# Local attention with scores by row halves, stationary values, and softmax sums sent through DRAM

### Which function is being tuned?

```python
h = shift_token(x)
q, k, v = split(h @ wqkv, 3)                  # 8 heads of 64
q, k = l2norm(q) * qs, l2norm(k) * ksc
q, k = rotary_xpos(q, k)
# windows of 128 tokens; a window looks at itself and at the one before
sim  = einsum('bhwid,bhwjd->bhwij', bq * 8.0, look_around(bk))   # 128 x 256
sim  = where((i < j) | (i > j + 128) | (j == -1), -max, sim)
attn = softmax(sim, -1)
o    = einsum('bhwij,bhwjd->bhwid', attn, look_around(bv))
x    = x + o @ wo
```

### What does the change do?

- Scores: k is stored once, without zeros, and each head is a product of 64 rows; two pairs of heads form one group with one signal.
- Values: v is the stationary operand and the transposed probabilities stream; the result has head dimensions on partitions and tokens along the row, so the transposes of o and their copy are gone. All four pairs come at the end of a tile, in one group.
- Inverted sums lie with tokens on partitions, and are needed along the row. They are written to DRAM transposed (1,024 single elements), and read back in two loads, each spread over 64 partitions. VectorE multiplies with them in the next tile, behind the masking.
- The factor 8 on q moves into the squares' scale and the floor; the sine products are one operation of two; x is transposed a tile earlier.

Of the two functions `tile` below, the first is VectorE's, the second TensorE's.

```diff
+                def spread(t, u, pair):
+                    wait(sp, inv_done, t)
+                    wait(sp, oT_done, t - 2)
+                    sp.dma_start(inv_rows[u].rearrange("h q -> q h"), inv_total[u][:, :], allow_slow_non_contiguous=True).then_inc(inv_stored[u], DMA)
+                    sp.wait_ge(inv_stored[u], (pair + 1) * DMA)
+                    for j in (0, 1):
+                        rows = inv_rows[u].rearrange("(o p j) q -> j o p q", o=1, j=2)[j]
+                        sp.dma_start(inv_wide[u][j * HEAD_DIM:(j + 1) * HEAD_DIM, :, :],
+                                     rows.to_broadcast([HEAD_DIM, PAIRS, P])).then_inc(inv_spread[u], DMA)
+
+                def step(t, u):
+                    reload(t, u)
+                    store(t - 1, 1 - u)
+                    load_res(t + 1, 1 - u)
...
                 def turned_k(t, u):
                     wait(dve, kT_ps, t)
                     wait(dve, s_ps, t - 1)
-                    for j in (0, 1):
-                        half = slice(j * HEAD_DIM, (j + 1) * HEAD_DIM)
-                        dve.tensor_copy(kT[half, :, j, u, :], ps_T[half, 1, :, :]).then_inc(kT_sb.sem, 1)
+                    dve.tensor_copy(kT[:, :, u, :], ps_T[:, 0, :, :]).then_inc(kT_sb.sem, 1)
...
+                def scale_o(t, u, pair):
+                    dve.wait_ge(inv_spread[u], (pair + 1) * 2 * DMA)
+                    wait(dve, pv_done, t)
+                    wait(dve, y_ps, t - 1)
+                    dve.tensor_tensor(oT[:, :, :], ps_o[:, :, :], inv_wide[u][:, :, :], ALU.mult).then_inc(oT_done.sem, 1)
...
                 def tile(t, u, i, more):
                     which = 2 if first(t) else u
-                    mask_pair(t, u, i, 0, which)
-                    mask_pair(t, u, i, 1, which)
-                    mask_pair(t, u, i, 2, which)
+                    mask_pair(t, u, 0, which)
+                    mask_pair(t, u, 1, which)
+                    mask_pair(t, u, 2, which)
+                    mask_pair(t, u, 3, which)
+                    if not first(t):
+                        scale_o(t - 1, 1 - u, i + u - 1)
+                    if more:
+                        rotate(t + 1, 1 - u, 0)
+                    if more:
+                        norms(t + 1)
                     if not first(t):
                         add_residual(t - 1, 1 - u, i + u - 1)
-                    mask_pair(t, u, i, 3, which)
-                    if more:
-                        rotate(t + 1, 1 - u, 0)
-                    if more:
-                        norms(t + 1)
                     if more:
                         rotate(t + 1, 1 - u, 1)
                         normalise_k(t + 1, 1 - u)
-                    wait(dve, exp_done, t)
-                    dve.reciprocal(inv_total[:, :], total[:, :]).then_inc(inv_done.sem, 1)
+                    invert_total(t, u)
                     if more:
                         turned_k(t + 1, 1 - u)
-                    wait(dve, inv_done, t)
-                    wait(dve, pv_done, t)
-                    wait(dve, oT_ps, t - 1)
-                    dve.tensor_tensor(o[:, :].rearrange("p (h d) -> p h d", h=HEADS),
-                                      ps_o[:, :].rearrange("p (h d) -> p h d", h=HEADS),
-                                      inv_total[:, :].unsqueeze(2).to_broadcast([P, HEADS, HEAD_DIM]), ALU.mult)\
-                        .then_inc(o_done.sem, 1)
...
-                    pe.matmul(ps_s[:, p % 2, :, :].rearrange("q j k -> q (j k)"), qT[:, p, :],
-                              kT[:, p, :, :, :].rearrange("d j a k -> d (j a k)"), start=True, stop=True)\
-                        .then_inc(s_ps.sem, 1)
+                    for p in (2 * b, 2 * b + 1):
+                        for j in (0, 1):
+                            half = slice(j * HEAD_DIM, (j + 1) * HEAD_DIM)
+                            mm = pe.matmul(ps_s[:, j, p % 2, :], qT[half, p, :],
+                                           kT[half, p, :, :].rearrange("d a k -> d (a k)"), start=True, stop=True)
+                    mm.then_inc(s_ps.sem, 1)
...
+                def values(t):
+                    wait(pe, v_sb, t)
+                    wait(pe, oT_done, t - 1)
+                    for p in range(PAIRS):
+                        wait(pe, pT_sb, t, p + 1)
                         for a in (0, 1):
-                            mm = pe.matmul(ps_o[:, cols], pT[:, p % 2, 2 * j + a, :], v[:, a, cols],
-                                           start=(a == 0), stop=(a == 1))
+                            for j in (0, 1):
+                                h = 2 * p + j
+                                mm = pe.matmul(ps_o[j * HEAD_DIM:(j + 1) * HEAD_DIM, p, :], v[:, a, h * HEAD_DIM:(h + 1) * HEAD_DIM],
+                                               pT[:, p, 2 * j + a, :], start=(a == 0), stop=(a == 1))
                     mm.then_inc(pv_done.sem, 1)
...
                 def tile(t, u, i, more):
                     wait(pe, qT_sb, t)
                     wait(pe, kT_sb, t)
                     scores(t, 0)
+                    if more:
+                        project(t + 1, 1 - u, 0)
                     scores(t, 1)
-                    if not first(t):
-                        turn_o(t - 1)
-                    scores(t, 2)
-                    if more:
-                        turn_x(t + 1, 1 - u, i + u)
-                    if not first(t):
-                        project_out(t - 1)
-                    pT_pair(t, 0, more)
-                    scores(t, 3)
-                    if more:
-                        project_qk(t + 1)
-                    pT_pair(t, 1, more)
-                    values(t, 0)
+                    if more:
+                        project(t + 1, 1 - u, 1)
+                    pT_pair(t, 0, more)
+                    pT_pair(t, 1, more)
+                    if not first(t):
+                        project_out(t - 1)
                     pT_pair(t, 2, more)
-                    values(t, 1)
                     if more:
-                        project_v(t + 1)
-                    if more:
+                        project_v(t + 1, 1 - u)
                         turn_q(t + 1)
                     pT_pair(t, 3, more)
+                    if more and not before_last(t):
+                        turn_x(t + 2, u, i + 1)
+                    values(t)
                     if more:
                         turn_k(t + 1)
-                    values(t, 2)
-                    values(t, 3)
```

More of the change, by code:

```diff
@@ L143, in window_attention @@
         spare = s.sbuf("spare", [P, 2])
[L144 to L148, removed]
+        total = [s.sbuf(f"total{u}", [P, HEADS]) for u in (0, 1)]
+        inv_total = [s.sbuf(f"inv_total{u}", [P, HEADS]) for u in (0, 1)]
+        inv_wide = [s.sbuf(f"inv_wide{u}", [P, PAIRS, P]) for u in (0, 1)]
+        pT = s.sbuf("pT", [P, PAIRS, 4, P])
+        oT = s.sbuf("oT", [P, PAIRS, P])
         y = [s.sbuf(f"y{u}", [P, DIM]) for u in (0, 1)]
@@ L161, in window_attention @@
         y_stored = [s.sem(f"y_stored{u}") for u in (0, 1)]
+        inv_stored = [s.sem(f"inv_stored{u}") for u in (0, 1)]
+        inv_spread = [s.sem(f"inv_spread{u}") for u in (0, 1)]
         c = lambda name, n=1: s.count(name, n)
@@ L164, in window_attention, with before_last @@
         rot_ready, squared, normed2 = c("rot_ready"), c("squared", 2), c("normed2")
[L165 to L170, removed]
+        norm_floor, norm_inv = c("norm_floor"), c("norm_inv", 2)
+        cos_done, sin_done, turned_done, k_done = c("cos_done", 2), c("sin_done", 2), c("turned_done", 2), c("k_done")
+        qT_ps, kT_ps, qT_sb, kT_sb = c("qT_ps"), c("kT_ps"), c("qT_sb"), c("kT_sb")
+        s_ps, s_masked, bias_done = c("s_ps", 2), c("s_masked", HEADS), c("bias_done", PAIRS)
+        exp_done, pT_ps, pT_sb, pv_done = c("exp_done", HEADS), c("pT_ps", PAIRS), c("pT_sb", PAIRS), c("pv_done")
+        inv_done, oT_done = c("inv_done"), c("oT_done")
         y_ps, y_done = c("y_ps"), c("y_done")
+        def before_last(t):
+            return isinstance(t, int) and t == TILES - 2
         with nc.Block() as block:
@@ L185, in load_res, with store, reload @@
                     sp.dma_start(x_res[u][:, :], x_in[bass.ds(t * P + 1, P), :]).then_inc(res_loaded[u], DMA)
+                def store(t, u):
+                    wait(sp, y_done, t)
+                    sp.dma_start(x_out[bass.ds(t * P + 1, P), :], y[u][:, :]).then_inc(y_stored[u], DMA)
+                def reload(t, u):
+                    wait(sp, hT_ps, t)
+                    wait(sp, rot_ready, t)
+                    load(t + 2, u)
                 for u in (0, 1):
@@ L198, in _ @@
                     prefetch(sp)
[L200 to L212, removed]
+                reload(0, 0)
+                def spread(t, u, pair):
[11 more added lines that the diff above has]
+                    load_res(t + 1, 1 - u)
+                spread(0, 0, 0)
+                with sp.Fori(0, TILES // 2 - 2) as i:
```

(150 more changed lines are left out.)

76 lines of the change are left out of this document (25 added, 51 removed).

### What does the profiler show before the change?

The page is one execution under the profiler, slowest core; times in us unless marked ns, Lnnn a source line. Parts: engine busy times, 40 slices in busy tenths (PEclk is TensorE's granted clock), DMA queues, the critical chain, the costliest instruction groups (busy, mean ns, idle before and its releaser), DMA issues. The chain is left out here.

```text
span 3444.9 us, 60426 instructions
## 1 busy us (share of the span) xinstructions
PE 2983.1 (87%) x19560; PEld 2145.8 (62%) x19561; DVE 1872.1 (54%) x4730; ACT 1147.5 (33%) x2530; POOL 647.9 (19%) x674
## 2 busy tenths in 40 slices
PE   4867766799999648998899999979989999997998
PEld 1456655799999636666566666635546666664554
DVE  4766664311111269998577777622337777774343
ACT  1530022122222133333455555511125555553111
POOL 0000020122222113333222122110112122211221
PEclk9989986699999879999899999989989999998999
DMA  1049954255555531110211101011111111111111
GB/s 69 25 136 318 314 169 150 102 179 179 180 181 182 179 119 32 33 36 28 65 31 34 34 27 34 26 62 46 31 58 35 34 31 31 34 34 40 54 53 34
DMA packets 195725, 296.30 MB, mean 86 GB/s; under 512 B 18058, under 2 KB 137635, under 8 KB 195494
## 3 DMA queue, kind: packets, MB, share of 16 engines
q1 hardware_dynamic: 171292, 238.25, 21.3%
q10 hardware_dynamic: 17418, 37.76, 3.3%
q0 software_dynamic: 6912, 18.88, 1.8%
HBM read 254.26 MB, written 40.57 MB: 86 GB/s over the span
## 5 line engine op out<-in xcount | busy, mean ns | idle before, releaser
L238 POOL TENSOR_TENSOR win_inv_norm<-win_norm,win_minus_half 128x8 f32<-128x8 f32 x128 | 215.3, 1700 | 886.2 <-DVE win_norm L360 886.2
L280 ACT ACTIVATE win_probs<-win_masked,win_bias,win_q_gain 128x256 f32<-128x256 f32 x512 | 303.8, 598 | 8.5 <-issue 8.5
L509 PE MATMUL win_ps_s<-win_kT,win_qT 128*128 128x512 f32 x512 | 262.0, 615 | 24.9 <-DVE win_kT L377 19.7
L2294 PEld LDWEIGHTS expert_ps_h<-expert_xT,expert_w_up 128*128 128x128 f32 x2304 | 270.8, 193 | 5.5 <-issue 1.9
L2294 PE MATMUL expert_ps_h<-expert_xT,expert_w_up 128*128 128x128 f32 x2304 | 271.4, 276 | 1.3 <-DVE expert_xT L2258 0.7
L2313 PE MATMUL expert_ps_y<-first_low,expert_hT 128*128 x1152 | 260.4, 379 | 0.0
L538 PE MATMUL win_ps_o<-win_v,win_pT 128*128 128x64 f32 x2048 | 249.9, 270 | 0.0
L538 PEld LDWEIGHTS win_ps_o<-win_v,win_pT 128*128 128x128 f32 x2048 | 243.9, 192 | 0.0
L458 PE MATMUL win_ps_qk<-last_w_qkv,win_hT 128*128 128x512 f32 x512 | 235.7, 604 | 1.1 <-issue 1.1
L387 DVE CUSTOM_DVE_ANT_0 win_masked<-win_ps_s,win_mask 128x256 f32<-128x256 f32 x512 | 196.5, 421 | 63.2 <-issue 62.6
L2313 PEld LDWEIGHTS expert_ps_y<-first_low,expert_hT 128*128 128x128 f32 x1152 | 213.3, 190 | 26.1
(11 more groups left out here) (263 smaller groups left out, 5396.8 us busy)
## 6 DMA issues: line engine op xcount, KB each, us to landing
expert_w_up<-expert_up SPq DMA_DIRECT2D x72, 1024.0 KB, 5.0
first_low<-taps_by_start SPq DMA_DIRECT2D x64, 576.0 KB, 5.7
first_low<-taps_by_start ACTq DMA_DIRECT2D x64, 576.0 KB, 5.9
first_low<-expert_down SPq DMA_DIRECT2D x8, 1024.0 KB
first_low<-out_rows SPq DMA_DIRECT2D x16, 512.0 KB, 8.9
win_rot<-rotary SPq DMA_DIRECT2D x64, 128.0 KB, 2.1
inner<-win_y SPq DMA_DIRECT2D x64, 128.0 KB, 1.7
ffn_x<-inner SPq DMA_DIRECT2D x16, 512.0 KB, 4.5
```

What stands on the lines that cost most here:

```text
L238: pool.tensor_tensor(inv_norm[:, a, :], norm2[:, a, :], minus_half[:, :], ALU.pow)\
L280: act.activation(probs[:, p % 2, j, :], masked[:, p % 2, j, :], ACT.Exp, bias=bias[:, p, j:j + 1], scale=q_gain[u][:, h:h + 1], accum_out= ...
L509: pe.matmul(ps_s[:, p % 2, :, :].rearrange("q j k -> q (j k)"), qT[:, p, :], kT[:, p, :, :, :].rearrange("d j a k -> d (j a k)"), start=Tr ...
L2294: mm = pe.matmul(ps_h[:, u, n, f * P:(f + 1) * P], w_up[u][:, k, cols], xT[u][:, k, :], start=(k == 0), stop=(k == KT - 1))
```

### What were the times without the change?

| | before |
|---|---|
| time, median of 3 runs | 3439.22 us |
| the profiled execution's own time | 3446.7 us |
| its span | 3444.9 us |
| TensorE busy (share of the span) | 2983.1 us (87%) |
| VectorE busy | 1872.1 us (54%) |
| ScalarE busy | 1147.5 us (33%) |
| GpSimd busy | 647.9 us (19%) |
| values of the two layers, first to last | 1669.7 to 3136.1 us, with the first layer's feed-forward between |
| VectorE, product or sum over 128x512 | 0.69 us each |
| VectorE, sum of squares / masking of one head / addition of the residual | 1.21 / 0.42 / 0.43 us |
| VectorE, q_gain | 0.68 us |
| GpSimd, one power of 128x8 | 1.69 us |

### What was predicted before the run?

The prediction took the loop through DRAM (about 9 us plus 7.6 us of VectorE, 16.6 us) to bound the tile, just above VectorE's 15.7 us. At 16.7 us, 1.5 us off 64 tiles is 96 us: 3343 us, range 3270 to 3475.

### Did it help?

The edit cost 9.5% of the run time.

The changed kernel takes 3769.71 us (median of 4 runs, 3759.94 to 3770.3), the kernel before 3441.56 us beside it: a ratio of 1.0947 (95% interval 1.0924 to 1.0969). It is 328 us slower, or 5.1 us for each of the 64 tiles.

The account below looks back on a forecast made before the run.

Parts of the forecast that it names:

- The halves overlap on TensorE, and TensorE then stops setting the tile: TensorE in window-attention tiles: 64-row score halves and 64-column value weights overlap, 1.7 us less each; VectorE then sets the period.
- The inversion of one tile, the round trip, and VectorE's work up to the next inversion form a loop: Between tiles: about 9 us through DRAM plus 7.6 us of VectorE from scaling to next inversion, 16.6 us asked.
- The round trip takes about 9 us: Inverted sums through DRAM: 4.4 us for 1,024 four-byte packets, about 2 to land, 2.5 for the two loads.
- VectorE's order asks 15.7 us, so the change brings 1.5 us a tile: VectorE per tile: operations fall from 14.4 to about 12.1 us, plus about 3.5 us of waits; 1.5 us off each tile.
- The savings that the prediction names: VectorE's operations per tile: one k copy for two, no gain, one sine product for two; 14.4 to about 12.1 us.
- Its 8.6 us for 20 passes of 512 columns at 0.44 us: TensorE in one tile of the kernel before: scores and projections, 20 passes at about 0.44 us, 8.6 us.
- The strongest way to a slower kernel is a longer round trip, which both engines wait out: DRAM round trip of 12 us instead of 9, VectorE and TensorE waiting: 19.6 us a tile, 3525 us; chance of slower 0.26.
- A slower TensorE clock as the cause: Rival from a follow-up, not the prediction: new order and lower TensorE clock cost the time, about 3490 us without DRAM; no chance given.

### Why was the prediction wrong?

It forecast 3343 us, 3% faster; the kernel takes 3769.71 us, 9.5% slower. The main cause is the write of the inverted sums as 1,024 single elements, in a loop that every tile goes round: with the same 4 KB written as 128 runs of 32 bytes (so that the values are divided by other tokens' sums) the kernel took 3419.21 us, 350 us less.

- *"The halves overlap on TensorE, and TensorE then stops setting the tile": the first part right, the second only for the changed kernel.* 32 passes of 128 columns with 64-column weights run in 1.97 us, and 8 score passes of 256 columns in 1.14 us; 16 value passes alone took 1.90 us before. That is about half the time a pass for the values, with twice the columns; at the 0.44 us that the prediction read for 512 columns, the 32 passes would take 3.5 us and the 8 score passes 1.8 us. TensorE is busy 17.7 of 24 us in a stretch of the new kernel. In the fastest run, without transport and with the residual added before the norms, it is busy 90% of 2700 to 2900 us, so there it nearly fills the tile again. The Trainium skill, TensorEngine Tiling (Array Packing), section Key Properties, says that different tiles of the array can load weights and multiply in parallel; the trace agrees, with 32 passes in 1.97 us.
- *"The inversion of one tile, the round trip, and VectorE's work up to the next inversion form a loop": right, and it sets the tile.* Its parts in one tile, 0.22 + 11.50 + 4.44 + 7.83 us, add up to the 23.99 us from one inversion to the next. With the transposed write made twice, the write took 7.2 us more and the tile 7.4.
- *"The round trip takes about 9 us": the step that failed.* It took about 15 us, and 16 in the tile shown. The write was put at 6.4 us: 4.4 for packets at 69 ns, the mean of the main queue, and 2 to land. It took 10.8 (median of the 64 tiles). The mean packet of that queue carries 1.4 KB and these carry 4 bytes, and the mechanism differs too: the 1,040 packets occupied the 16 engines for 0.5 us on average and were over within 2 us of the issue, and the loads were released some 9 us later. What passes in between stays open. The loads were put at 2.5 us from a contiguous 128 KB load that lands in 2.1 us. They land in 3.7, and the scaling started 4.4 us after their issue (both medians). Made twice, the transposed write cost 7.4 us more a tile (4243.17 us); as 128 runs of 32 bytes it landed in 1.4 us. So the price goes with the single elements, not with the bytes or with DRAM as such; whether a packet of 4 bytes costs more than one of 32 was not separated. The Trainium skill, DMA: Bandwidth & Descriptors, section Rules for kernel authors, states that a non-contiguous last dimension becomes one descriptor per element; the queue's packets agree, with 66,560 more for the 64 added writes, 1,040 each for 1,024 elements.
- *"VectorE's order asks 15.7 us, so the change brings 1.5 us a tile": also wrong, by 2 us.* Without the way through DRAM the kernel took 3414.17 us, 17.7 us a tile, a gain of only 26 us over before. VectorE's operations fill about 12.0 us of that tile, close to the 12.1 forecast; its waits for scores and for k's transposes, put at 3.5 us, took 5.7. (The savings that the prediction names, one copy of k for two, no gain, one sine product for two, come to about 1.5 us by the rows, not to the 2.3 it took off: the durations of VectorE's operations now add up to 12.8 us a tile, and they fill less because neighbours overlap a little. Its 8.6 us for 20 passes of 512 columns at 0.44 us should be 8.8. Neither decides the outcome.) The prediction overlooked a buffer: the projection of v writes the PSUM rows that the output projection used, so it waits until VectorE has added the residual, and the change puts that behind the norms. TensorE stood still for 1.48 us there, and the transposes of q, the last probabilities, the values and k's transposes follow in its order. With the residual added before the norms, still without transport, the kernel took 3336.61 us: 78 us, or 1.2 us a tile, come back with that one move, and the wait falls to 0.24 us. The tile is then 16.43 us, still 0.7 us above the forecast, with 4.6 us of waits on VectorE.
- *"The strongest way to a slower kernel is a longer round trip, which both engines wait out": the right way, with 12 us too short where it took about 15, and 26% too little weight.* VectorE waited 309.9 us before the scaling in all, TensorE 299.1 us for the scaled values.
- *A slower TensorE clock as the cause* falls: the granted clock was 0.87 to 0.89 of full speed in the changed stage and 1.00 without the way through DRAM. It follows the pause. In the loop shown it accounts for 0.72 us, the wait for the output projection, at most: 46 us of the 328.

With the transfers kept and VectorE scaling later, so that 3.4 us of its work lie between scaling and the next inversion instead of 7.8, the kernel took 3593.07 us and waited for the loads in three tiles only. TensorE's and the sync engine's orders were changed in the same run, so the later scaling alone is not shown to be what ended the wait. What sets the 20.3 us a tile of that order was not settled.

### What carries over to other kernels?

When a value leaves an engine by DMA and comes back to the same engine one tile later, draw the loop: the round trip plus that engine's work between the return and the next departure must be shorter than the tile, however idle the queue looks. Price a transposing DMA by its number of elements, from the time until something that waits for a like transfer is released, and not from the queue's mean packet, and if none is in the trace, treat its time as unknown and ask how late it could come. And when operations are taken off the busiest engine, follow shared buffers as well as operations: here a buffer that two products shared kept back 78 of the 101 us that the rest of the change gained without that wait.

### What did the runs show of the hardware?

- A 4 KB write from 128 partitions to DRAM as 1,024 single elements took 9.1 to 12.1 us, from its issue to that of the loads that wait for it, and landed in 1.4 us as 128 runs of 32 bytes; a second one issued right behind the first added 7.4 us a tile. In the tile shown its 1,040 packets occupied the 16 engines for 0.5 us on average and were over within 2 us of the issue, 9 us before the loads were released.
- Two loads of 128 KB that each read four rows of 512 bytes into 64 partitions landed in 3.7 us (median), where the contiguous 128 KB load took 2.4 us in the same run and 2.1 before.
- TensorE ran slower behind its long pause. After 4.54 us without work the 8 passes of the output projection took 3.78 us, as the row below from the changed kernel shows; without the pause they took 1.99 us. The granted clock from 2955.3 to 2963.4 us was 0.60, a mix of the levels of 1.2 and 2.4 GHz. The Trainium skill, TensorE: Matmul & The Clock Gate, Part 1, says that the throttled state is the default and that activity releases it; the two durations agree.

```profile
2956.13 3.78 PE L561 MATMUL win_ps_v<-last_w_o,win_oT 128*128 128x256 f32 x8 [4.54 <-DVE win_oT L428]
```
